# Channel mixing of a fused eight-batch block cut into an input phase and a gate phase

## The edit

The input side (statistics, normalising, transposing, shifting, mixing, key product, relu, square) becomes one phase and the gate side (receptance and value products, sigmoid, gating, output normalising, adding) another. Statistics of batches 0 to 6 are taken at units of attention batches 6 and 7, and batches 0 to 5 are normalised on GpSimd. Transposes, shifts, mixes and keys of one batch per unit run at units 8 to 15 of batch 7. Behind attention the rest is written out as one list for each engine, in which the units of the last chain are interleaved by hand. The output is normalised on ScalarE (scale and bias) for batches 0 to 6. The square of relu goes to GpSimd, and to ScalarE for batch 7. The mix is x_prev + mu (x - x_prev), with the difference on GpSimd and the shift copy on VectorE; ScalarE's two scaled copies are gone. Buffers that were double hold all batches, value results use three banks, and the epsilon is added on VectorE where only the power is left to GpSimd.

```diff
-MIX_AT = {(NB - 1, 2): 0, (NB - 1, 7): 1, (NB - 1, 11): 2, (NB - 1, 15): 3, (NB, 4): 4, (NB, 8): 5}
-MIX_STEPS = NB + 4
...
+        XNS = at("XNS", [128, NB, NT, D], spare_at)
+        KS = at("KS", [128, NB, T], spare_at + 4 * NB * T)
+        XMR = at("XMR", [128, NB, T], w_at)
+        XMK = at("XMK", [128, 2, T], w_at + 4 * NB * T)
+        XD = at("XD", [128, 2, T], w_at + 4 * (NB + 2) * T)
+        XS = at("XS", [128, 2, T + 2], w_at + 4 * (NB + 4) * T)
+        OUT_BANKS = [PA[0], PB[0][:, 0:512], PV]
+        LAST = NB - 1
+        IN_SLOT, OUT_SLOT = (4, PRE), (AGAIN, ROUTE)
...
+        def input_stats(v, b):
+            v.wait_ge(S2["x_done"], b + 1)
+            if b >= 2:
+                v.wait_ge(*((f_ln, b - 1) if b < NB else (f_ln_v, b - NB + 1)))
+            stats_of(v, IN_SLOT[b % 2], lambda i: xcols(b, i), f_stats, b * 2)
+            if b == LAST:
+                add_eps(v, IN_SLOT[b % 2], b * 2 + 2, f_stats)
+        def input_rstd(pool, b):
+            if b == LAST:
+                power(pool, IN_SLOT[b % 2], b * 2 + 3, f_stats, f_rstd)
+            else:
+                rstd_of(pool, IN_SLOT[b % 2], eps5, f_stats, (b + 1) * 2, f_rstd, b * 2)
+        def input_normal(eng, b):
+            normalise(eng, IN_SLOT[b % 2], lambda i: xcols(b, i), lambda i: XNS[:, b, i, :], f_rstd,
+                      b * 2 + (1 if b == LAST else 2), f_ln if b < NB - 2 else f_ln_v)
+        def shift_in(pe, b):
+            pe.wait_ge(*((f_ln, b + 1) if b < NB - 2 else (f_ln_v, b - NB + 3)))
+            if b < 2:
+                pe.wait_ge(S2["a_free"], NB * NG * 6)
+            else:
+                pe.wait_ge(f_xs, b - 1)
+            for i in range(NT):
+                m = pe.transpose(PA[b % 2][:, i * 128:(i + 1) * 128], XNS[:, b, i, :], ident)
+            m.then_inc(f_xs_ps, 1)
+        def shift_out(v, b):
+            v.wait_ge(f_xs_ps, b + 1)
+            if b >= 2:
+                v.wait_ge(f_diff, b - 1)
+                v.wait_ge(f_mix, 2 * (b - 1))
+            nc.vector.tensor_copy(XS[:, b % 2, 2:T + 2], PA[b % 2][:, :]).then_inc(f_xs, 1)
+        def difference(pool, b):
+            pool.wait_ge(f_xs, b + 1)
+            pool.wait_ge(f_const, 1)
+            if b >= 2:
+                pool.wait_ge(f_mix, 2 * (b - 1))
+            pool.tensor_tensor(XD[:, b % 2, :], XS[:, b % 2, 2:T + 2], XS[:, b % 2, 1:T + 1],
+                               ALU.subtract).then_inc(f_diff, 1)
+        def mix(v, b):
+            v.wait_ge(f_diff, b + 1)
+            if b >= 2:
+                v.wait_ge(f_k_ps, b - 1)
+            for name, dst in (("mu_k", XMK[:, b % 2, :]), ("mu_r", XMR[:, b, :])):
+                nc.vector.scalar_tensor_tensor(out=dst, in0=XD[:, b % 2, :], scalar=w(name), in1=XS[:, b % 2, 1:T + 1],
+                                               op0=ALU.mult, op1=ALU.add).then_inc(f_mix, 1)
+        def key(pe, b):
+            pe.wait_ge(f_mix, 2 * b + 1)
+            if b >= 2:
+                pe.wait_ge(f_k, b - 1)
+            else:
+                pe.wait_ge(S2["a_free"], NB * NG * 6)
+            pe.matmul(PB[0][:, b % 2 * 512:(b % 2 + 1) * 512], w("wkk"), XMK[:, b % 2, :], start=True,
+                      stop=True).then_inc(f_k_ps, 1)
+        def key_relu(act, b):
+            act.wait_ge(f_k_ps, b + 1)
+            if b >= 2:
+                act.wait_ge(f_k2, b - 1)
+            nc.scalar.activation(QS[:, b % 2, :], PB[0][:, b % 2 * 512:(b % 2 + 1) * 512], ACT.Relu).then_inc(f_k, 1)
+        def key_square(pool, b):
+            pool.wait_ge(f_k, b + 1)
+            pool.tensor_tensor(KS[:, b, :], QS[:, b % 2, :], QS[:, b % 2, :], ALU.mult).then_inc(f_k2, 1)
+        def last_square(act):
+            act.wait_ge(f_k, NB)
+            nc.scalar.activation(KS[:, LAST, :], QS[:, LAST % 2, :], ACT.Square).then_inc(f_k2_last, 1)
+        def receptance(pe, b):
+            pe.wait_ge(f_mix, 2 * b + 2)
+            if b >= 2:
+                pe.wait_ge(f_sig, b - 1)
+            else:
+                pe.wait_ge(S2["p_ready"], 2 * NB * NG * 6)
+            for i in range(NT):
+                m = pe.matmul(ONE_B[b % 2][:, i * 128:(i + 1) * 128], XMR[:, b, i * 128:(i + 1) * 128], w("wr"),
+                              start=True, stop=True)
+            m.then_inc(f_r_ps, 1)
+        def gate_of(act, b):
+            act.wait_ge(f_r_ps, b + 1)
+            nc.scalar.activation(XMR[:, b, :], ONE_B[b % 2][:, :], ACT.Sigmoid).then_inc(f_sig, 1)
+        def out_bank(b):
+            return PA[1] if b == LAST else OUT_BANKS[b % 3]
+        def value(pe, b):
+            if b == LAST:
+                pe.wait_ge(f_k2_last, 1)
+                pe.wait_ge(f_xs, NB)
+            else:
                 pe.wait_ge(f_k2, b + 1)
-                if b >= 1:
-                    pe.wait_ge(f_gated, b)
-                if beside_attention(s):
-                    pe.wait_ge(f_sig, b + 1)
-                for i in range(NT):
-                    m = pe.matmul(PA[1][:, i * 128:(i + 1) * 128], KA[:, b % 2, i * 128:(i + 1) * 128],
-                                  w("wvv"), start=True, stop=True)
-                m.then_inc(f_out_ps, 1)
-        def mix_scalar(act, s, part):
-            if has_work(s, 2) and part == 0:
-                b = s - 2
-                act.wait_ge(f_k_ps, b + 1)
-                if b >= 2:
-                    act.wait_ge(f_out_ps, b - 1)
-                nc.scalar.activation(KA[:, b % 2, :], PA[0][:, :], ACT.Relu).then_inc(f_k, 1)
-            if has_work(s, 1) and part == 1:
-                b = s - 1
-                act.wait_ge(f_xs_ps, b + 1)
-                act.wait_ge(*((f_mix, b * 2) if b else (f_const, 3)))
-                nc.scalar.activation(XS[:, 2:T + 2], xs_bank(b)[:, :], ACT.Copy).then_inc(f_xs, 1)
-                act.wait_ge(f_xs, b + 1)
-                for k in range(2):
-                    nc.scalar.activation(PR[:, k, :], XS[:, 1:T + 1], ACT.Identity,
-                                         scale=MU[:, k:k + 1]).then_inc(f_prev, 1)
-            if has_work(s, 2) and part == 2:
-                b = s - 2
-                act.wait_ge(f_r_ps, b + 1)
-                if b >= 2:
-                    act.wait_ge(f_gated, b - 1)
-                nc.scalar.activation(SG[:, b % 2, :], r_bank(b)[:, 0:T], ACT.Sigmoid).then_inc(f_sig, 1)
-        def interleave(eng, mix, parts, offsets):
-            def after(b, u):
-                for part, offset in zip(parts, offsets):
-                    if units_before(b, u, offset) in MIX_AT:
-                        mix(eng, MIX_AT[units_before(b, u, offset)], part)
-            return after
-        def rest(eng, mix, parts):
-            for s in range(len(MIX_AT), MIX_STEPS):
-                for part in parts:
-                    mix(eng, s, part)
+                if b >= 3:
+                    pe.wait_ge(f_gated, b - 2)
+                else:
+                    pe.wait_ge(*((f_xs, NB - 1), (f_k, NB - 1), (S2["ot_ready"], NB * NG))[b])
+            for i in range(NT):
+                m = pe.matmul(out_bank(b)[:, i * 128:(i + 1) * 128], KS[:, b, i * 128:(i + 1) * 128], w("wvv"),
+                              start=True, stop=True)
+            m.then_inc(f_out_last if b == LAST else f_out_ps, 1)
+        def gated(v, b):
+            v.wait_ge(f_sig, b + 1)
+            v.wait_ge(*((f_out_last, 1) if b == LAST else (f_out_ps, b + 1)))
+            nc.vector.tensor_tensor(flat(b), out_bank(b)[:, :], XMR[:, b, :],
+                                    ALU.mult).then_inc(f_gated_last if b == LAST else f_gated, 1)
+        def output_stats(v, b):
+            if b == LAST:
+                v.wait_ge(f_gated_last, 1)
+                stats_of(v, 4, lambda i: XNS[:, b, i, :], l_stats2, 0)
+                add_eps(v, 4, 2, l_stats2)
+                return
+            slot = OUT_SLOT[b % 2]
+            v.wait_ge(f_gated, b + 1)
+            if b >= 2:
+                v.wait_ge(f_ln2, b - 1)
+            stats_of(v, slot, lambda i: XNS[:, b, i, :], f_stats2, b * 3)
+            v.wait_ge(f_stats2, b * 3 + 2)
+            nc.vector.tensor_scalar(NM[:, 0, b % 2, :], mv[:, slot, :, 0], -1.0, 0.0, ALU.mult, ALU.add)
+            add_eps(v, slot, b * 3 + 2, f_stats2)
+        def output_rstd(pool, b):
+            slot = OUT_SLOT[b % 2]
+            power(pool, slot, (b + 1) * 3, f_stats2, f_rstd2)
+            pool.wait_ge(f_rstd2, b * 2 + 1)
+            pool.tensor_tensor(NM[:, 1, b % 2, :], NM[:, 0, b % 2, :], rstd[:, slot, :], ALU.mult).then_inc(f_rstd2, 1)
+        def output_normal(act, b):
+            slot = OUT_SLOT[b % 2]
+            act.wait_ge(f_rstd2, (b + 1) * 2)
+            for i in range(NT):
+                ins = nc.scalar.activation(XNS[:, b, i, :], XNS[:, b, i, :], ACT.Identity,
+                                           bias=NM[:, 1, b % 2, i:i + 1], scale=rstd[:, slot, i:i + 1])
+            ins.then_inc(f_ln2, 1)
+        def output_add(pool, b):
+            pool.wait_ge(f_ln2, b + 1)
```

(208 more changed lines are left out.)

## What the kernel has to compute

```python
x = x + _layernorm(_L0_attn_ref(_layernorm(x), ...))   # attention, 16 heads
x = x + _layernorm(_L0_ffn_ref(_layernorm(x), ...))    # 8 experts, top 2
x = x + _layernorm(_L1_attn_ref(_layernorm(x), ...))   # causal attention, 4 key groups
x = x + _layernorm(_L1_ffn_ref(_layernorm(x), ...))    # channel mixing:

def _reference_tuple_inner(x, W_r, W_k, W_v, mu_r, mu_k):
    x_prev = jnp.concatenate([jnp.zeros((B, 1, C), x.dtype), x[:, :-1, :]], axis=1)
    xr = mu_r * x + (1.0 - mu_r) * x_prev
    xk = mu_k * x + (1.0 - mu_k) * x_prev
    r = sigmoid(xr @ W_r.T)
    k_act = jnp.square(relu(xk @ W_k.T))
    return r * (k_act @ W_v.T)
```

## Where the time went without the edit

| what | value |
| --- | --- |
| median of 3 runs | 1100.65 us (1096.03 to 1101.78) |
| profiled execution | 1096.47 us |
| its span | 1094.7 us |
| PE busy | 921.3 us (84%) |
| VectorE (DVE) busy | 863.5 us (79%) |
| ScalarE (ACT) busy | 705.4 us (64%) |
| GpSimd (POOL) busy | 576.1 us (53%) |

### Profiler output for the unedited kernel

The page is one execution under the profiler, slowest core; times in us unless marked ns, Lnnn a source line. Parts: engine busy times, 40 slices in busy tenths (PEclk is TensorE's granted clock), DMA queues, the critical chain, the costliest instruction groups (busy, mean ns, idle before and its releaser), DMA issues.

```text
span 1094.7 us, 20665 instructions
## 1 busy us (share of the span) xinstructions
PE 921.3 (84%) x7233; PEld 451.0 (41%) x7233; DVE 863.5 (79%) x1849; ACT 705.4 (64%) x1351; POOL 576.1 (53%) x711
## 2 busy tenths in 40 slices
PE   1699999899999999824999987799899898999663
PEld 0122333232323233223887764345455454454342
DVE  5788888788888898343778988778989888688595
ACT  1288887778787787702777762466676676667631
POOL 1424364758585543553214475768788786321154
PEclk9999999899999999856999998698999999998887
DMA  7464462627272722402778774313124223110011
GB/s 206 102 181 143 139 190 82 179 111 208 103 218 82 222 78 107 143 19 88 238 242 266 226 222 116 87 35 93 56 47 101 65 47 73 53 32 2 1 30 48
DMA packets 86928, 128.15 MB, mean 117 GB/s; under 512 B 12324, under 2 KB 59684, under 8 KB 85796
## 3 DMA queue, kind: packets, MB, share of 16 engines
q1 hardware_dynamic: 82728, 118.42, 37.3%
q0 software_dynamic: 4096, 8.40, 2.8%
HBM read 64.13 MB, written 62.13 MB: 115 GB/s over the span
## 4 chain that ended last, share of the span: by engine, by line
PE 32%; DVE 12%; POOL 4%; ACT 3%; issue 2%; DMA 1%; SPq 1%; POOLq 0%; ACTq 0%; DVEq 0%
PE PS L567 5%; PE PV L513 5%; DVE MX L757 4%; PE PS L1245 4%; PE PS L1247 4%; PE PS L1246 4%; PE PS L529 2%; DVE stat L252 1%; PE PM L459 1%; DVE YM L281 1%; PE PS L543 1%; ACT arena L690 1%; PE PV L1286 1%; PE PV L1256 1%; PE PM L501 1%
## 5 line engine op out<-in xcount | busy, mean ns | idle before, releaser
L757 DVE TENSOR_REDUCE MX<-PS 128x2 f32<-128x1024 f32 (+2 forms) x448 | 505.5, 1140 | 108.2 <-PE PS L567 54.6
L690 ACT ACTIVATE arena<-PS 128x512 f32<-128x512 f32 (+1 forms) x896 | 459.1, 566 | 150.6 <-PE PS L533 68.2
L567 PE MATMUL PS<-ops 48*128 48x512 bf16 (+3 forms) x1024 | 288.6, 357 | 34.9 <-DVE MX L757 19.2
L513 PE MATMUL PV<-arena,VO 128*32 128x512 f32 (+3 forms) x2048 | 240.4, 542 | 1.2 <-ACT arena L690 1.2
L533 PE MATMUL PS<-ops 50*128 50x512 bf16 x512 | 167.6, 390 | 15.9 <-ACT arena L690 8.9
L567 PEld LDWEIGHTS PS<-ops 48*128 48x128 bf16 x1024 | 72.0, 95 | 229.2 <-issue 160.3
L529 PE MATMUL PS<-ops 50*128 50x512 bf16 (+1 forms) x384 | 122.7, 365 | 15.2 <-DMA ops<-MT 8.5
L273 POOL TENSOR_TENSOR ve<-mv,eps 128x4 f32<-128x4 f32 x56 | 15.4, 275 | 201.5 <-DVE mv L261 201.3
L1368 DVE TENSOR_TENSOR HL<-H,HH 128x512 fp32r<-128x512 f32 x92 | 70.5, 766 | 20.9 <-ACT HH L1312 19.3
L1345 POOL TENSOR_TENSOR ZL<-ZF,ZH 128x512 fp32r<-128x512 f32 x23 | 30.1, 1310 | 86.2 <-ACT ZH L1326 82.5
L1121 POOL DMA_INDIRECT grouped_rows<-ZB,SLOT x64 | 63.2, 987 | 19.5 <-issue 18.0
(11 more groups left out here) (180 smaller groups left out, 1713.9 us busy)
## 6 DMA issues: line engine op xcount, KB each, us to landing
WB<-expert_weights SPq DMA_DIRECT2D x46, 512.0 KB, 5.1
grouped_rows<-RT SPq DMA_DIRECT2D x80, 256.0 KB, 2.8
ops<-scratch_q SPq DMA_DIRECT2D x64, 192.0 KB, 5.1
expert_weights<-WST SPq DMA_DIRECT2D x8, 1024.0 KB, 7.3
scratch_q<-SPL SPq DMA_DIRECT2D x16, 384.0 KB, 2.6
ops<-scratch_k SPq DMA_DIRECT2D x32, 192.0 KB, 4.2
ZTK<-grouped_rows SPq DMA_DIRECT2D x23, 256.0 KB, 4.4
grouped_rows<-YOUT SPq DMA_DIRECT2D x23, 256.0 KB, 4.7
```

The costliest lines, as they stand in the source:

```text
L513: m = pe.matmul(PV[32 * j:32 * j + 32, q0(t):T], VO[:, b % 2, t, kv, :], P[:, u % 4, j, q0(t):T], start=(t == 0), stop=(t == NT - 1))
L567: m = pe.matmul(bank[:, at:at + keys(i)], QO[r, b % 2, h // 2, i * 128:(i + 1) * 128], KO[r, b % 2, keys_at(h), 0:keys(i)], start=at == 0, ...
L690: nc.scalar.activation(dst, src, ACT.Exp).then_inc(S["p_ready"], 1)
L757: nc.vector.tensor_reduce(mx, src, AX.X, ALU.max).then_inc(S["a_free"], 1)
```

## Forecast, written ahead of the run

VectorE alone was taken to set the pace behind attention. From 1100.65 us, 17 us off the tail and 2 us ahead of it gave 1081.7 us; predicted 1081 us, 8 in 10 between 1072 and 1091.

## Measured

Faster: a run takes 1.0% less time than it did.

| | before | after |
| --- | --- | --- |
| median | 1100.65 us (5 runs, 1096.03 to 1102.49) | 1086.23 us (5 runs, 1085.62 to 1092.49) |
| ratio | | 0.9896, 95% interval 0.9851 to 0.9940 |
| span of the profiled execution | 1094.7 us | 1090.7 us |

A forecast was written before the change was run, and what follows sets the result against it.

The forecast's parts named there:

- Two steps ahead of the tail: Attention batches 6 and 7: the last two groups' 28 us may become 25 us; earlier VectorE work takes back 1 us.
- That 24 us less on VectorE take 17 us off the tail: Behind attention: about 24 us of some 50 us of VectorE work goes, of which 17 us comes off the tail.
- The term for waits: Tail: batch 7's own chain, from drain through output, statistics, shift, key and value, leaves VectorE waiting about 7 us.
- what comes in: Tail, VectorE: an added shift copy and the small epsilon and negated-mean operations, about 2 us.
- the statistics and mixes moved forward: Tail, VectorE: four statistics of x and most mixes move ahead, estimated at 8 us.
- That the 28 us of attention's last two groups may become 25: Batch 7's last two attention groups: VectorE has room for the added work; 28 us may become 25 us.
- That the earlier VectorE work takes back 1 us: Attention batches 6 and 7: VectorE work moved earlier takes back 1 us of the last two groups' gain.
- The way to the other side: Last eight attention units: inline keys wait for GpSimd and VectorE, 3 us each, ending at 1108 us; slower: 0.03.

## Afterwards

### Why the prediction was right, and which of its terms were mis-sized

The forecast was 1081 us, between 1072 and 1091, faster than before; measured were 1086.2 us, a ratio of 0.9896. The direction was right, and so was the main mechanism, VectorE's work taken out of the tail (the time from attention's last drain to the end). Of the 19.6 us of gain that were summed, 10 to 11 us came by the two ratios and by the second pair of medians (14.4 us by the first). Two steps ahead of the tail failed, and they failed in the same direction.

- **Main cause of the gain: shown.** The tail, in which VectorE set the pace (before, it was busy for 48.6 of the first 52.2 us), fell from 62.9 to 48.8 us. Most of it is the input phase that now runs beside attention: with transposes, shifts, mixes, keys and squares run behind attention, and everything else as changed, the kernel took 1100.4 us, the time of before (ratio 1.0030). There the phase took about 20.7 us alone; beside attention it stretched attention by about 9.4 us, so 11.3 us were hidden. Normalising on ScalarE is the second part: with it back on VectorE the tail took 4.0 us more and the kernel 3.3 us.
- **That 24 us less on VectorE take 17 us off the tail**: 20.0 us less (49.7 to 29.7 us) and 14.1 us off it. The term for waits was well sized: VectorE's idle time rose by 5.9 us, and 7 us were forecast. What was mis-sized is what comes in: the epsilon, the negated mean, one shift copy and batch 7's own add cost 1.9 + 2.7 + 0.7 + 0.7 = 6.0 us, not 2. Sixteen of them, on 128x4 elements each, cost 4.6 us. Two smaller errors nearly cancel: four of the input normalisings left the tail and not five (4.5 us, not 5.6), as one of the six counted lay ahead of attention's last drain already; and the statistics and mixes moved forward were worth 9.6 us, not 8.
- **That the 28 us of attention's last two groups may become 25**: this step failed. They took 28.87 us. VectorE was taken to have room there because it was idle; with the phase it is 9.7 to 9.8 of 10 us busy, and part of that is no work: the mix for the gate (XMR) and GpSimd's difference, each with two inputs in SBUF, go one after the other, so XMR lasts 1.53 us instead of 0.75. With the square off GpSimd a batch still took 2.93 us, with the difference off it too it took 2.52 us. The Trainium skill, in "SBUF — State Buffer", section "Who interferes with whom", says: "A DVE instruction with two SBUF inputs contends with a GpSimd instruction that reads SBUF". The traces agree, with these numbers; the shift copy, which reads PSUM, kept its 0.69 us beside GpSimd's square. Taking the turns away did not bring the two groups below 27.4 us, though: the last became 2.0 us shorter and the one before it 2.0 us longer, with VectorE's added work and TensorE at a granted clock of 0.88 instead of 1.00. The square on GpSimd costs 1.5 us in another way: attention's last drain stands on ScalarE behind a relu that waits for it, and starts 1.67 us after the product that it drains, against 0.17 us with the square on ScalarE. Besides, the phase starts late, which no run tested: VectorE waits 4.8 us in one piece for GpSimd's power behind attention batch 6's output, which stands in line behind 3.1 us of normalising for batch 5's mix.
- **That the earlier VectorE work takes back 1 us**: this step failed too. From the end of batch 5's third group to the middle of batch 7 the changed kernel took 70.7 and 71.2 us against 65.9 and 67.5 us. With statistics and normalising taken out of there it took 66.4 us. Single groups vary there in either kernel, but two do not, and in them the work costs 3.1 to 4.6 us: in one trace 1.2 us where the statistics stand on VectorE ahead of a divide for which TensorE waits, and 2.1 us in the next group, where TensorE does the same operations at a granted clock of 0.70 in the mean (a part of it at 1.2 instead of 2.4 GHz) after idling 1.6 us instead of 0.5 us. That the fall of the clock follows from that idle time is the likeliest reading, as the granted clock of that group is 0.69 to 0.79 in all six traces with the work and 1.00 in the three without, but no run changed the idle time alone.
- **The way to the other side, that each inline key holds TensorE for 3 us**: seen, but smaller. One batch of the phase takes 2.9 us, and attention's own work is part of that; the phase costs attention about 9.4 us in all where 24 us had been reckoned.

The sum of the terms as measured is -14.1 + 0.8 + 4.2 = -9.1 us, from two traces of each kernel. Not tried was another order in which the last chain's transposes and projection come ahead of the first gate product and a key on TensorE, though the gaps there (VectorE 4.54 of 10 us busy) are the largest left in the tail.

### What to carry to other kernels

Where one engine sets the pace of a tail, moving its work beside an earlier stage pays only the difference between the work and what it costs that stage: here about 20.7 us of work cost 9.4 us and hid 11.3 us. Read the idle time of an engine as room only after asking which of its new operations will have to take turns with another engine's, and which waiting operation they will stand in front of. Ask the same of each list that runs in order: a drain that was ready stood 1.67 us behind a relu that was not. Count the small operations that come with a rearrangement: each of 128x4 elements took 0.2 to 0.4 us.

### What the runs showed of the hardware

- A VectorE operation that is held up beside GpSimd counts as busy: in the changed kernel VectorE reads 9.70 of 10 us busy beside GpSimd at 9.71, while seven XMR operations took 9.9 us that take 5.2 us with GpSimd out of the way. A share of busy time near ten tenths need not be work; the mean of one operation against its shortest shows it.
- A GpSimd difference of 128x512 elements took 1.04 us where it met no mix and 1.48 us where it met one, and the mix behind it 1.53 us instead of 0.75: both records show their wait as duration.
- Normalising four tiles of 128x128 took 3.12 us on GpSimd and 1.1 us on VectorE.
